# VectorE drains in place of waits on its own semaphores, in three edge passes of a graph network

**Trace summary.** How to read it: one execution, slowest core, us unless ns; L and a number is a source line. 1 busy time by engine, 2 the same in 40 slices (tenths; PEclk the granted TensorE clock), 3 DMA queues, 4 the chain that set the end, 5 groups by cost and what they waited for, 6 DMA issues and landing times.

```text
span 17430.9 us, 127100 instructions
## 1 busy us (share of the span) xinstructions
PE 4859.7 (28%) x21002; PEld 3803.9 (22%) x21002; DVE 7643.5 (44%) x17556; ACT 1055.3 (6%) x4649; POOL 12920.3 (74%) x13050
## 2 busy tenths in 40 slices
PE   3222222221777777777700000000051000000002
PEld 2111111110666666666500000000031000000001
DVE  6554545453555555555521111111124555555555
ACT  0000000000000000000100000000031000000000
POOL 5777777777777777777667777777766777777775
PEclk7555555555555555555555555555575555555555
DMA  3322222222333333333211111111133333333332
GB/s 79 86 79 75 79 76 78 77 77 60 104 104 104 104 104 104 104 105 104 64 45 52 52 50 52 51 51 52 50 123 120 107 105 107 106 105 107 106 105 56
DMA packets 1464873, 1467.51 MB, mean 84 GB/s; under 512 B 727276, under 2 KB 1226435, under 8 KB 1464678
## 3 DMA queue, kind: packets, MB, share of 16 engines
q1 hardware_dynamic: 1029846, 830.49, 15.6%
q0 software_dynamic: 416960, 533.81, 11.6%
q10 hardware_dynamic: 18000, 102.41, 1.5%
HBM read 863.07 MB, written 602.69 MB: 84 GB/s over the span
## 4 chain that ended last, share of the span: by engine, by line
POOL 52%; issue 19%; PE 3%; DVE 1%; POOLq 1%; DMA 0%; ACT 0%; DVEq 0%; ACTq 0%; SPq 0%
POOL gat L613 51%; PE pair L1072 1%; POOL start_rows L592 1%; PE pair L1106 0%; PE bank L1022 0%; PE bank L1023 0%; PE pair L1017 0%; DVE yb L1684 0%; PE bank L1059 0%; POOLq L610 0%; PE bank L1064 0%; POOL r L630 0%; PE pair L862 0%; POOLq L611 0%; DVE sel L1681 0%
## 5 line engine op out<-in xcount | busy, mean ns | idle before, releaser
L613 POOL DMA_INDIRECT gat<-tab_b,gi x3125 | 3219.5, 1030 | 952.4 <-issue 951.2
L580 POOL DMA_INDIRECT perm<-at,ag_idx x3125 | 3081.4, 986 | 1103.3 <-issue 952.4
L613 POOL DMA_INDIRECT gat<-tab_x,gi x3125 | 3046.0, 975 | 1058.8 <-issue 1058.8
L613 POOL DMA_INDIRECT gat<-tab_t,gi x3125 | 3034.5, 971 | 952.4 <-issue 952.4
L1001 PE MATMUL pair<-ident,tails 128*64 128x128 f32 (+1 forms) x20 | 4.9, 421 | 8021.8 <-DVE tails L1428 4013.0
L1542 DVE TENSOR_TENSOR run_sb<-p,gat 128x320 f32<-128x320 f32 x625 | 318.7, 510 | 3339.0 <-DMA gat<-tab_x,gi 3339.0
L980 PE MATMUL pair<-blk,ohb 128*128 128x65 f32 x7500 | 1763.0, 422 | 0.0
L1001 PEld LDWEIGHTS pair<-ident,tails 128*64 128x64 f32 (+1 forms) x20 | 3.1, 168 | 8023.5 <-DVE tails L1428 4013.4
L980 PEld LDWEIGHTS pair<-blk,ohb 128*128 128x128 f32 x7500 | 1645.2, 329 | 73.7 <-DVE ohb L1372 0.3
L1250 DVE TENSOR_TENSOR oh_s<-iota_bf,st_sh 128x490 bf16<-128x490 bf16 x625 | 417.6, 668 | 1709.4 <-DMA perm<-at,ag_idx 1707.1
L1642 DVE TENSOR_TENSOR pr<-gat,cur 128x320 f32<-128x320 f32 x625 | 309.4, 495 | 1526.2 <-DMA gat<-tab_t,gi 1524.3
(11 more groups left out here) (285 smaller groups left out, 10808.4 us busy)
## 6 DMA issues: line engine op xcount, KB each, us to landing
edge<-start_rows SPq DMA_DIRECT2D x250, 800.0 KB
run<-run_sb SPq DMA_DIRECT2D x250, 800.0 KB, 4.1
blk<-perm SPq DMA_DIRECT2D x750, 165.0 KB, 2.2
run<-run_sb SPq DMA_DIRECT2D x125, 900.0 KB, 4.4
at<-in_edge_attr SPq DMA_DIRECT2D x625, 160.0 KB, 4.8
start_rows<-zeros ACTq DMA_DIRECT2D x125, 800.0 KB
tab_t<-trow SPq DMA_DIRECT2D x98, 512.0 KB, 2.6
perm<-at,ag_idx POOLq DMA_INDIRECT x3125
```

The lines of the kernel that those rows point to most:

```text
L580: pool.indirect_dma_start(perm_d, rows(perm_d, ag_idx[tp][:, k, s:s + 1]), at[tp][:, s, k, :], None).then_inc(a_sc[tp], 16)
L613: pool.indirect_dma_start(gat[:, k, s, 0:width], None, table, rows(table, gi[tp][:, s, k:k + 1])).then_inc(g_in[k], 16)
```

**Starting point.**

| quantity | value |
|---|---|
| median of 3 runs | 17426.06 us (17424.1 to 17437.1) |
| the profiled execution's own time | 17432.64 us |
| its span in the profile | 17430.9 us |
| mean granted TensorE clock | 0.517 of full speed |
| GpSimd (POOL) busy | 12920.3 us, 74% |
| VectorE (DVE) busy | 7643.5 us, 44% |
| TensorE (PE) busy | 4859.7 us, 28% |
| ScalarE (ACT) busy | 1055.3 us, 6% |
| VectorE in 5000 to 8500 us (within pass b) | 1794.60 us of 3500 |
| VectorE in 9500 to 12000 us (within pass c) | 392.89 us of 2500 |
| VectorE in 13500 to 17000 us (within pass d) | 1977.70 us of 3500 |

**Computes.**

```python
# layer 0: edge pass b, segment maximum (and layer 1's segment_sum of edge_attr beside it)
edge_features = jnp.concatenate([x_i, x_j - x_i], axis=-1)
h = jax.nn.relu(edge_features @ W1 + b1)
edge_messages = h @ W2 + b2
out = jax.ops.segment_max(edge_messages, dst, num_segments=x.shape[0])
...
# layer 2: edge pass c, segment sum
msg_sum = jax.ops.segment_sum(feature[src], dst, num_segments=N)
...
# layer 3: edge pass d, attention with a running softmax
a = (kw * qw).sum(-1) * rel_pri[:, etype].T / sqrt_d
amax = jax.ops.segment_max(a, dst, num_segments=n)
ex = jnp.exp(a - amax[dst])
denom = jax.ops.segment_sum(ex, dst, num_segments=n)
alpha = ex / denom[dst]
h = jax.ops.segment_sum(m * alpha[:, :, None], dst, num_segments=n)
```

**Change tried.** In the three edge passes, the waits of VectorE for semaphores that VectorE itself increments are taken out, and `v.drain()`, which holds VectorE's queue until its pipeline is empty, stands between dependent instructions instead. Increments that only VectorE waited for are dropped too. Waits for other engines and for DMA stay. A `v.nop` is added at the head of each tile.

```diff
--- before.py
+++ after.py
@@ -1347,14 +1347,13 @@
                 return zst[:, :, 0:width] if first else run_view(1 - tp, width)[:, :, KS - 1, :]
 
             def open_max(t, tp, k, first):
-                TT(p1[:], previous(tp, k, F, first), spread(pn[tp][:, :, k], F), ALU.add).then_inc(b_p1, 1)
+                TT(p1[:], previous(tp, k, F, first), spread(pn[tp][:, :, k], F), ALU.add)
 
             def run_max(t, tp, k):
                 n = t * KS + k
                 if k == 0:
                     v.wait_ge(r_out[tp], sides(0, t, tp))
                 v.wait_ge(b_msg, n + 1)
-                v.wait_ge(b_p1, n + 1)
                 TT(run_view(tp, F)[:, :, k, :], p1[:],
                    bank[2 + (tp + k) % 2][:, 0:SUB * F].rearrange("p (s f) -> p s f", s=SUB), ALU.max
                    ).then_inc(b_s, 1)
@@ -1384,25 +1383,21 @@
             def phase_b(t, tp, first):
                 v.wait_ge(b_st, t * 3 + 3)
                 v.wait_ge(e_in[tp], sides(0, t, tp))
+                v.nop(nofuse=True)
                 for k in range(KS):
                     n = t * KS + k
                     back = (t, tp, k - 2) if k >= 2 else None if first else (t - 1, 1 - tp, k + KS - 2)
                     was_first = first and k == 2
-                    if not (first and k == 0):
-                        v.wait_ge(b_a, n)
-                    TT(t1[:], cur[:], spread(ct[tp][:, :, k], F), ALU.mult).then_inc(b_t1, 1)
+                    v.drain()
+                    TT(t1[:], cur[:], spread(ct[tp][:, :, k], F), ALU.mult)
                     if back:
-                        if not was_first:
-                            v.wait_ge(b_s, n - 2)
                         open_max(*back, was_first)
-                    v.wait_ge(b_t1, n + 1)
-                    if not (first and k == 0):
-                        v.wait_ge(b_u, n)
+                    v.drain()
                     TT(cur[:], t1[:], edge0[tp][:, :, k, :], ALU.add).then_inc(b_a, 1)
                     if back:
                         run_max(*back)
+                    v.drain()
                     gathered(v, 0, t, k)
-                    v.wait_ge(b_a, n + 1)
                     if not (first and k < 2):
                         v.wait_ge(b_tr, n - 1)
                     TT(ub[(tp + k) % 2][:], cur[:], gat[:, k, :, 0:F], ALU.add).then_inc(b_u, 1)
@@ -1416,8 +1411,9 @@
             add_bucket(T * PER - 1, PER - 1, False)
             v.wait_ge(p_ac, T * PER)
             for k in (KS - 2, KS - 1):
-                v.wait_ge(b_s, (T - 1) * KS + k)
+                v.drain()
                 open_max(T - 1, 0, k, False)
+                v.drain()
                 run_max(T - 1, 0, k)
 
             klink = Link(v, ch_k, 0)
@@ -1532,12 +1528,12 @@
             def phase_c(t, tp, first):
                 v.wait_ge(c_st, t * 2 + 2)
                 v.wait_ge(r_out[tp], sides(1, t, tp))
+                v.nop(nofuse=True)
                 for k in range(KS):
                     n = t * KS + k
-                    if not (first and k == 0):
-                        v.wait_ge(c_s, n)
-                    TT(p1[:], previous(tp, k, F, first), spread(ct[tp][:, :, k], F), ALU.mult).then_inc(c_t1, 1)
-                    v.wait_ge(c_t1, n + 1)
+                    v.drain()
+                    TT(p1[:], previous(tp, k, F, first), spread(ct[tp][:, :, k], F), ALU.mult)
+                    v.drain()
                     gathered(v, 1, t, k)
                     TT(run_view(tp, F)[:, :, k, :], p1[:], gat[:, k, :, 0:F], ALU.add).then_inc(c_s, 1)
             each_iteration(v, phase_c)
@@ -1608,59 +1604,49 @@
 
             def decay(t, tp, k, first):
                 n, q = t * KS + k, (tp + k) % 2
-                if not (first and k == 0):
-                    v.wait_ge(d_acc, n)
-                TT(ta[:], before3(tp, k, first)[:, :, :, 0:HR], spread(al[q][:], HR), ALU.mult).then_inc(d_ta, 1)
+                TT(ta[:], before3(tp, k, first)[:, :, :, 0:HR], spread(al[q][:], HR), ALU.mult)
 
             def accumulate(t, tp, k):
                 n, q = t * KS + k, (tp + k) % 2
-                v.wait_ge(d_ta, n + 1)
-                v.wait_ge(d_wm, n + 1)
                 TT(rows3(tp)[:, :, k, :, 0:HR], ta[:], wm[q][:], ALU.add).then_inc(d_acc, 1)
 
             def phase_d(t, tp, first):
                 v.wait_ge(d_st, t * 3 + 3)
                 v.wait_ge(e_in[tp], sides(1, t, tp))
                 v.wait_ge(r_out[tp], sides(2, t, tp))
+                v.nop(nofuse=True)
                 for k in range(KS):
                     n, q = t * KS + k, (tp + k) % 2
                     back = (t, tp, k - 1) if k else None if first else (t - 1, 1 - tp, KS - 1)
-                    if not (first and k == 0):
-                        v.wait_ge(d_q, n)
-                    TT(t1[:], cur[:], spread(ct[tp][:, :, k], F), ALU.mult).then_inc(d_t1, 1)
+                    v.drain()
+                    TT(t1[:], cur[:], spread(ct[tp][:, :, k], F), ALU.mult)
                     if back:
                         weigh(*back)
-                    v.wait_ge(d_t1, n + 1)
-                    if not (first and k == 0):
-                        v.wait_ge(d_pr, n)
-                        v.wait_ge(d_ar, n)
+                    v.drain()
                     TT(cur[:], t1[:], edge0[tp][:, :, k, :], ALU.add).then_inc(d_q, 1)
                     if back:
                         decay(*back, first and k == 1)
-                    v.wait_ge(d_q, n + 1)
+                    v.drain()
                     gathered(v, 2, t, k)
                     TT(pr[:], gat[:, k, :, 0:F], cur[:], ALU.mult).then_inc(d_pr, 1)
                     if back:
                         accumulate(*back)
-                    v.wait_ge(d_pr, n + 1)
-                    if not (first and k == 0):
-                        v.wait_ge(d_dm, n * 2)
-                    v.tensor_reduce(ar[:], pr[:].rearrange("p s (h d) -> p s h d", h=H), AX, ALU.add
-                                    ).then_inc(d_ar, 1)
-                    TT(mp[:], before3(tp, k, first)[:, :, :, HR], spread(pn[tp][:, :, k], H), ALU.add
-                       ).then_inc(d_mp, 1)
-                    v.wait_ge(d_ar, n + 1)
-                    v.wait_ge(d_mp, n + 1)
+                    v.drain()
+                    v.tensor_reduce(ar[:], pr[:].rearrange("p s (h d) -> p s h d", h=H), AX, ALU.add)
+                    TT(mp[:], before3(tp, k, first)[:, :, :, HR], spread(pn[tp][:, :, k], H), ALU.add)
+                    v.drain()
                     mx = rows3(tp)[:, :, k, :, HR]
-                    TT(mx, mp[:], ar[:], ALU.max).then_inc(d_m, 1)
-                    v.wait_ge(d_m, n + 1)
+                    TT(mx, mp[:], ar[:], ALU.max)
+                    v.drain()
                     if not (first and k < 2):
                         v.wait_ge(d_ex, n * 2 - 2)
                     TT(dm[q][:, 0], mp[:], mx, ALU.subtract).then_inc(d_dm, 1)
                     TT(dm[q][:, 1], ar[:], mx, ALU.subtract).then_inc(d_dm, 1)
             each_iteration(v, phase_d)
             weigh(T - 1, 0, KS - 1)
+            v.drain()
             decay(T - 1, 0, KS - 1, False)
+            v.drain()
             accumulate(T - 1, 0, KS - 1)
 
             def gather3(b):
```

**Predicted.** GpSimd's gather issues were taken to bound all three passes; 72 us less in pass b and 75 us more in pass d cancel, giving 17,430 us, between 17,360 and 17,500 us.

**Effect.** Slower: a run takes 1.0% more time than it did.

The kernel after takes 17610.24 us (median of 6 runs, 17600.76 to 17616.08) against 17427.38 us for the kernel before (6 runs, 17424.1 to 17437.1). The ratio is 1.0103, with a 95% interval of 1.009 to 1.0116: slower. The profiled executions span 17594.7 and 17430.9 us, 163.8 us apart.

What follows compares the result with a forecast made beforehand.

Steps and rivals of the forecast that it cites:

- 72 us less in pass b: Pass b: later VectorE starts move the edge sum past the gather start it hits, 0.23 us in about half of 625 groups.
- 75 us more in pass d: Pass d: the same delay of 0.1 to 0.2 us moves instructions onto gather starts, 0.24 us in a similar share of groups.
- no term for pass c: Pass c: GpSimd was said to bound it too, but the sum counted changed holds only in passes b and d.
- the mechanism that was named: Gather issues: VectorE holds something GpSimd needs for its first 0.36 us or so; holds cost about 280 us (b), 97 us (d).
- VectorE's own waits and the drains don't lie on the path: VectorE: costs of semaphore waits or drains stay off the path, as it idles 1526 us in pass d, 2.4 us a group.
- the 0.1 us estimated: VectorE: a drain letting the instruction before it finish costs some 0.1 us where today's instructions overlap.
- the 0.5 us estimated: VectorE: drains add about 0.5 us a group, which its idle time absorbs.

**Why the prediction was wrong.**

The change made the kernel slower by 1.0% where no change was forecast, and the time, 17,610 us, lies above the range of 17,360 to 17,500 us. The sum had 72 us less in pass b and 75 us more in pass d, which cancel, and no term for pass c. Measured were 21.3 us less, 133.4 us more and 55.8 us more: the mechanism that was named is the right one, but both terms were mis-sized and the third was missing.

**Main cause.** The gather issues of GpSimd, which set the end, take longer because more of them start while VectorE runs a tensor_tensor with both inputs in SBUF. Their busy time changed by -21.3 us in pass b, +55.8 us in pass c and +133.4 us in pass d, +167.9 us in all, and the span by +163.8 us; on another chip, where the same change cost 1.0029, it was -45.1, +52.0 and +48.1, +55.0 us in all, against 54.4 us of span. An issue that starts d us after such an instruction of 320 elements, d between 0.05 and 0.36, takes 0.36 - d us more than its 0.94: in pass d one that started 0.06 us after took 1.24 us, and one 0.21 us after a tensor_reduce took 0.95 us.

By the Trainium skill (SBUF — State Buffer, section "Who interferes with whom"), a VectorE instruction with two SBUF inputs contends with a GpSimd instruction that reads SBUF, and a tensor_reduce on trn2 never contends. The traces agree: 319 issues that started under the tensor_reduce of pass d took 0.002 us more on average. The page's section "Summary: rules for kernel authors" has the second of the two to issue fully blocked until the first finishes; here an issue that starts 0.36 us into the 0.49 us instruction is no longer held, and the measurement decides.

**That VectorE's own waits and the drains don't lie on the path: right.** VectorE's idle time ahead of the product of pass d fell from 1526.2 to 1374.5 us, and GpSimd's idle time between issues stayed 952.4 us. A drain costs VectorE up to 0.19 us of start-to-start time, somewhat more than the 0.1 us estimated; a group of pass d takes VectorE 0.49 us longer from the product to the last of its large instructions (the decay of the running row), as the 0.5 us estimated.

**That what reaches the end are gather issues held by VectorE's instructions: right**, and it gives the whole difference of the profiled executions.

**That pass b would gain 72 us: too much.** The edge sum cur did move off the issues (71 us of holds became 27), but the one-hot instruction of the separate accumulation, 0.88 us long, came onto more of them (108 us became 145). The pass gained 21.3 us. The sum had no term for that instruction. It starts 0.41 us after the add behind the landing in both kernels, so it is the issues that lie elsewhere; that they do because those no longer held end earlier is likely, but no run shows it.

**That pass d would lose 75 us: too little.** It lost 133.4 us. The sum moved VectorE's instructions by 0.1 to 0.2 us after a landing and took one more hold in half of the groups. Behind the drains the decayed edge sum t1 starts 2.44 us after the product in place of 2.04 (medians), 0.40 us later and not 0.1 to 0.2, and the four tensor_tensors from t1 on, the last of them 0.49 us later, went from 65 to 166 us of holds together; the two at the landing went from 24 to 56.

**Pass c, put at nothing without a reason: the step that was missing altogether.** It has one tensor_tensor behind the landing (the running sum) and one behind that, and no issue starts under the second. The landing alone does not fix when the first one starts. With VectorE's own semaphore gone, in four groups of five the wait for the gathered rows sits on the tensor_tensor itself and no longer on an instruction ahead of it, and the running sum starts 0.06 us sooner (1.45 in place of 1.51 us after the last issue of its group ends). That puts it ahead of GpSimd's next issue more often, and the holds went from 93 to 150 us. The timelines show it. Before, 0.04 us behind the start of an issue, which takes its usual 0.94 us:

```profile
10004.13 0.94 POOL L613 DMA_INDIRECT gat<-tab_x,gi  x1 [0.30 <-issue]
10004.17 0.49 DVE L1542 TENSOR_TENSOR run_sb<-p,gat 128x320 f32<-128x320 f32 x1 [5.23 <-DMA gat<-tab_x,gi]
```

After, 0.08 us ahead of one:

```profile
10005.30 0.49 DVE L1538 TENSOR_TENSOR run_sb<-p,gat 128x320 f32<-128x320 f32 x1 [5.46 <-DMA gat<-tab_x,gi]
10005.38 1.23 POOL L613 DMA_INDIRECT gat<-tab_x,gi  x1 [0.30 <-issue]
```

It is shown within one trace: in the kernel before, the first group of each tile already has that wait on the running sum, which there starts 1.44 us after the last issue's end and holds issues for 27.4 us, while in the other four groups it starts at 1.51 to 1.52 us and holds them for 15.7 to 16.4 us each. In the kernel after all five hold them for 28.8 to 30.1 us. It is shown without a drain: when only the place of that wait was moved onto the tensor_tensor, in passes c and d, with all semaphores kept, pass c took 3010.9 us of issue time against 2966.0 us on the same chip, and the kernel 44.7 us more (pass b, untouched, differed by 13.1 us between the two traces, so 44.9 us is clear of that). And it is shown with all drains: when the wait got a no-op of its own in passes c and d, pass c fell to 2958.4 us, from 2996.0 us in a kernel on the same chip whose pass c was as the change has it, and the kernel took 0.9965 of the time of the kernel before. So the drains by themselves don't make the kernel slower.

**Why the same change costs 183 us in one measurement and 54 in another.** The cost hangs on where landings fall between issues, to a few hundredths of a us, and that differed: the last packet of a group's gathers ended 1.10 us after the last issue's end in the first measurement and 1.19 us in the other, and the running sum of the kernel before started at 1.51 and at 1.59 us. With the later landings more of them fall behind the next issue's start, and pass c of the kernel before reads 950 ns in place of 975. With this delay known, the smaller cost was forecast before it was measured, as a ratio of 0.998 to 1.004, and 1.0029 came. Why rows landed 0.08 us later there was not tested; no run separates the chip from its memory placement.

**What stays open.** How the 133.4 us of pass d divide between the drains and the sooner start at the landing. On the two later chips, whose landings are alike, they don't add up: pass d reads 979 ns in the kernel before, 978 ns with only the wait moved onto the product, 980 ns with the drains and the wait on a no-op of its own, and 995 ns with both. No run shows that for the first measurement. An unused tensor_reduce put ahead of t1, which only delays, gave a kernel with drains at 0.9969 of the kernel before and one without drains at 1.0019: a delay on VectorE can go either way. But for the kernel without drains 150 us more had been worked out by sliding the recorded starts, and 30 us came; the recorded starts do not stay where they are, since each held issue moves all that follow. So working from recorded starts gives signs and not sizes. The kernel after was not timed on the chip of those runs.

**What to carry to other kernels.**

Where GpSimd's DMA issues bound a stage, VectorE is not free because it has idle time: here shifts of its two-input SBUF instructions by 0.06 to 0.5 us moved the end by 0.2 to 1.0%, in either direction. Before such a change read in the timeline how far ahead of each issue these instructions start, and list every one, those right behind the wait for a landing first; then look in the built program at which instruction carries that wait. The size of such a gain or loss can be one measurement's alignment (1.0103 in one, 1.0029 in another, for the same two kernels), so measure it on more than one chip before it is kept.

**What the runs showed of the hardware.**

- A gather issue of 0.94 us takes 0.36 - d us more when it starts d us (0.05 to 0.36) after a 0.49 us fp32 tensor_tensor with both inputs in SBUF, and about 0.76 - d us more behind the 0.88 us scalar_tensor_tensor of 640 elements; behind a tensor_reduce (319 issues) or a maximum that reads PSUM (50 issues) it was 0.002 us on average. Two of its lines in pass b of the kernel after, 0.15 us apart:

```profile
6009.10 0.88 DVE L1371 SCALAR_TENSOR_TENSOR ohb<-iota_bf,lo_of,blk 128x640 f32<-128x640 bf16 x1
6009.25 1.55 POOL L613 DMA_INDIRECT gat<-tab_b,gi  x1 [0.30 <-issue]
```

- When the issue starts less than about 0.045 us after the tensor_tensor, the tensor_tensor gives way, by less: it takes 0.52 to 0.56 us in place of 0.49, and the issue its usual 0.94. The product of pass d that started 0.03 us ahead of an issue took 0.55 us.
- A semaphore wait that sits on the tensor_tensor lets it start some 0.06 us sooner than the same wait on an instruction ahead of it: 0.35 us after the last packet of the gathers against 0.41 us, medians of pass c.
- With an explicit drain between, a dependent tensor_tensor starts 0.56 to 0.59 us after a 0.49 us one; with a wait for its semaphore straight behind it 0.53 us, and with no wait left to do 0.40 us.
- The kernel before took 17,427 us in the first measurement and 17,321 and 17,317 us on the two later chips, with the runs of each measurement within 0.3% of each other.
